# Layer-norm casts moved from ScalarE to VectorE, the recurrence's relu moved with them, and the closing feed-forward matmuls split by sequence halves

### What is the reference?

```python
def _layernorm(x, axis=-1, eps=1e-5):
    m = jnp.mean(x, axis=axis, keepdims=True)
    v = jnp.var(x, axis=axis, keepdims=True)
    return (x - m) / jnp.sqrt(v + eps)
...
# first mixer: a gated recurrence (minGRU in log space), then a layer norm of h, plus its input
    k = jnp.einsum('btd,dh->bth', x, Wz) + bz
    log_coeffs = -jax.nn.softplus(k)
    log_z = -jax.nn.softplus(-k)
    log_tilde_h = _log_g(jnp.einsum('btd,dh->bth', x, Wh) + bh)
...
# last feed-forward part
    h = jnp.einsum('btc,cd->btd', x, weight)
    h = jnp.einsum('btc,cd->btd', h, aux_weight1)
    h = jnp.einsum('btc,cd->btd', h, aux_weight2)
    return jnp.tanh(h + bias)
...
x = x + _L0_attn_ref(_layernorm(x), ...)
x = x + _L0_ffn_ref(_layernorm(x), ...)
x = x + _L1_attn_ref(_layernorm(x), ...)
x = x + _L1_ffn_ref(_layernorm(x), ...)
```

### What does the change do?

There are four parts. In `ln_stats` the branch that let ScalarE cast is taken out, and VectorE casts and squares each tile (three layer norms). In the recurrence the relu of the second gate goes from ScalarE to VectorE, as an add and a max from PSUM. The fourth layer norm streams through three slots in other memory (`XB0`), with staging tiles there too. The closing feed-forward part normalises, multiplies and evicts by halves of the sequence: each stage has sixteen groups of 16 matmuls on two PSUM banks, a half waits only for the same half of the stage before, and the output tiles are used in two pairs in place of one set of four.

```diff
-                    if stage == "sv":
-                        k.dep(["scalar"], at=at or None)
-                        def csts2(s, kk=kk, n=n, sb=sb):
-                            s.activation(sb[:, 0:512], src(kk, n), AF.Copy)
-                            s.mark()
-                        k.S(csts2)
-                        k.dep(["vector"], at=at or None)
-                        def sqv(v, kk=kk, n=n, sb=sb):
-                            v.tensor_mul(sb[:, 512:1024], src(kk, n),
-                                         src(kk, n))
-                            v.mark()
-                        k.V(sqv)
-                        k.dep(["tensor"], ["scalar", "vector"])
-                    else:
-                        k.dep(["vector"], at=at or None)
-                        def cst(v, kk=kk, n=n, sb=sb):
-                            v.tensor_copy(sb[:, 0:512], src(kk, n))
-                            v.tensor_mul(sb[:, 512:1024], src(kk, n),
-                                         src(kk, n))
-                            v.mark()
-                        k.V(cst)
-                        k.dep(["tensor"], ["vector"])
+                    k.dep(["vector"], at=at or None)
+                    def cst(v, kk=kk, n=n, sb=sb):
+                        v.tensor_copy(sb[:, 0:512], src(kk, n))
+                        v.tensor_mul(sb[:, 512:1024], src(kk, n), src(kk, n))
+                        v.mark()
+                    k.V(cst)
+                    k.dep(["tensor"], ["vector"])
...
-                            stage_free=(None, None)):
+                            stage_free=(None, None), tiles=None):
...
-                        sb = bc16(SCR[si % 2])
+                        sb = bc16(_ap(tiles[si % 2]) if tiles
+                                  else SCR[si % 2])
...
-                rt = rtmp if p == 0 else SCR[3]
                 k.dep(["scalar"], at=at)
-                def ev_s(s, m=m, n=n, sl=sl, p=p, rt=rt):
+                def ev_s(s, m=m, n=n, sl=sl, p=p):
                     s.activation(C_B[:, sl], PB[n][:], AF.Sigmoid,
                                  bias=DRV[:, m:m + 1], scale=-1.0)
                     s.activation(zrow(p)[:], PB[n][:], AF.Sigmoid,
                                  bias=SM[:, m:m + 1], scale=1.0)
                     s.activation(grow(p)[:], PB[NT + n][:], AF.Sigmoid,
                                  bias=SM[:, 8 + m:9 + m], scale=1.0)
-                    s.activation(rt[:], PB[NT + n][:], AF.Relu,
-                                 bias=SM[:, 8 + m:9 + m], scale=1.0)
                     evs_done[(m, n)] = ("scalar", s.mark())
                 k.S(ev_s)
                 k.dep(["vector"], at=tmax(evs_done[(m, n)], last_mm[(m, n)]))
-                def ev_v(v, m=m, n=n, sl=sl, p=p, ti=ti, rt=rt):
+                def ev_v(v, m=m, n=n, sl=sl, p=p, ti=ti):
+                    v.tensor_scalar(rtmp[:], PB[NT + n][:], SM[:, 8 + m:9 + m],
+                                    0.0, OP.add, OP.max)
+                    v.chain()
                     v.scalar_tensor_tensor(grow(p)[:], grow(p)[:], 0.5,
-                                           rt[:], OP.min, OP.add)
+                                           rtmp[:], OP.min, OP.add)
...
+            if th == 0:
+                wo_th0 = ("tensor", k.snap("tensor"))
...
+        XBF32 = _ap(XB0).bitcast(F32)
+        ln4ring = Ring(k, [XBF32[:, 4096:5120], XBF32[:, 5120:6144],
+                           XBF32[:, 6144:7168]],
+                       ["l40", "l41", "l42"], issue_eng="sync",
+                       free=[wo_th0, wo_th0, wo_th0])
         ln4_rows = ln_stream_stats(
             lambda kk: SP1[kk * 128:(kk + 1) * 128, :],
-            ln4_gate, EX[0], EX[1], qring, stage="sg",
-            stage_free=(("rr0", k.snap("rr0")), ("rr1", k.snap("rr1"))))
-
-        xh4_last = {}
+            ln4_gate, EX[0], EX[1], ln4ring, stage="sg",
+            stage_free=(wo_th0, wo_th0),
+            tiles=(XBF32[:, 7168:7680], XBF32[:, 7680:8192]))
+
+        xh4_tok = {}
         li4 = 0
-        for kk in range(KT):
-            for h2 in range(NCH):
+        for h2 in range(NCH):
+            for kk in range(KT):
                 slot, tok = qring.load(li4, SP1[kk * 128:(kk + 1) * 128,
                                                h2 * CH:(h2 + 1) * CH])
                 eng = "vector" if li4 % 4 != 3 else "gpsimd"
-                at = tmax(tok, ln4_rows,
-                          phaseC_T if li4 < 2 else None)
-                k.dep([eng], at=at)
+                k.dep([eng], at=tmax(tok, ln4_rows))
...
+                xh4_tok[(kk, h2)] = tok2
...
-        for m in range(8):
-            a = (m % 2) * 4
-            at = tmax(*xh4_all, ("gd_fw1", 32)) if m == 0 else None
-            k.dep(["tensor"], at=at)
-            def mm1(t, m=m, a=a):
-                bank_wait(t, [a + i for i in range(NT)])
-                for n in range(NT):
-                    sl = slice(n * NSZ, (n + 1) * NSZ)
-                    for kk in range(KT):
-                        t.matmul(PB[a + n][:], fw1_sl(kk, m), XBF[kk][:, sl],
-                                 start=(kk == 0), stop=(kk == KT - 1))
-                t.mark()
-            k.T(mm1)
-            mtok = ("tensor", k.snap("tensor"))
-            k.dep(["vector"], at=tmax(mtok))
-            def em1(v, m=m, a=a):
-                for n in range(NT):
...
-            k.V(em1)
-        ev1_all = ("vector", k.snap("vector"))
...
+        NJ = CH // 512
+        em1_tok = {}
+        for h2 in range(NCH):
+            for m in range(8):
+                bs = (m % 2) * 4 + (h2 % 2) * 2
+                at = None
+                if m == 0:
+                    at = tmax(*(xh4_tok[(kk, h2)] for kk in range(KT)),
+                              *((("gd_fw1", 32),) if h2 == 0 else ()))
+                k.dep(["tensor"], at=at)
+                def mm1(t, m=m, bs=bs, h2=h2):
+                    bank_wait(t, [bs + j for j in range(NJ)])
+                    for j in range(NJ):
+                        n = h2 * NJ + j
+                        sl = slice(n * NSZ, (n + 1) * NSZ)
+                        for kk in range(KT):
+                            t.matmul(PB[bs + j][:], fw1_sl(kk, m),
+                                     XBF[kk][:, sl], start=(kk == 0),
+                                     stop=(kk == KT - 1))
+                    t.mark()
+                k.T(mm1)
+                mtok = ("tensor", k.snap("tensor"))
+                k.dep(["vector"], at=tmax(mtok))
+                def em1(v, m=m, bs=bs, h2=h2):
+                    for j in range(NJ):
+                        n = h2 * NJ + j
+                        sl = slice(n * NSZ, (n + 1) * NSZ)
+                        v.tensor_copy(h1_sl(m)[:, sl], PB[bs + j][:])
+                    tok = ("vector", v.mark())
+                    for j in range(NJ):
+                        banks[bs + j] = tok
+                    em1_tok[(h2, m)] = tok
...
-        for m in range(8):
-            a = (m % 2) * 4
-            at = tmax(ev2_all, ("gd_fa2", 32)) if m == 0 else None
-            k.dep(["tensor"], at=at)
...
+        oi3 = 0
+        for h2 in range(NCH):
+            for m in range(8):
+                bs = (m % 2) * 4 + (h2 % 2) * 2
+                at = None
...
+                slots = []
+                for j in range(NJ):
+                    n = h2 * NJ + j
                     sl = slice(n * NSZ, (n + 1) * NSZ)
...
-                sl = slice(n * NSZ, (n + 1) * NSZ)
-                slots.append(x3ring.load(ri3 + n,
-                                         SP1[m * 128:(m + 1) * 128, sl]))
-            k.dep(["scalar"], at=tmax(mtok, *out_free))
...
+                    slots.append((ri3 + j, x3ring.load(
+                        ri3 + j, SP1[m * 128:(m + 1) * 128, sl],
+                        gates=[sp1_done[(m, n // NHH, n % NHH)]])))
+                ri3 += NJ
+                k.dep(["scalar"],
+                      at=tmax(mtok, *(out_free[(oi3 + j) % 4]
+                                      for j in range(NJ))))
+                def em3(s, m=m, bs=bs, oi3=oi3):
+                    for j in range(NJ):
+                        s.activation(out_slots[(oi3 + j) % 4], PB[bs + j][:],
+                                     AF.Tanh, bias=SM[:, 40 + m:41 + m],
+                                     scale=1.0)
+                    tok2 = ("scalar", s.mark())
+                    for j in range(NJ):
+                        banks[bs + j] = tok2
+                k.S(em3)
...
+                    osl = out_slots[(oi3 + j) % 4]
...
+                    obch = "ob%d" % ((oi3 + j) % 4)
...
+                    out_free[(oi3 + j) % 4] = (obch, k.snap(obch))
+                oi3 += NJ
```

More of the change, by code:

```diff
@@ L250, in build @@
                    "ob0", "ob1", "ob2", "ob3",
-                   "qp0", "qp1", "ar0", "ar1"):
+                   "qp0", "qp1", "ar0", "ar1", "l40", "l41", "l42"):
             k.chan(cn)
@@ L488, in build @@
```

(120 more changed lines are left out.)

### Where does the old version spend its time?

How to read it: one execution, slowest core, us unless ns; L and a number is a source line. 1 busy time by engine, 2 the same in 40 slices (tenths; PEclk the granted TensorE clock), 3 DMA queues, 4 the chain that set the end, 5 groups by cost and what they waited for, 6 DMA issues and landing times.

```text
span 2994.5 us, 18783 instructions; the slowest of 8 cores (2973.3 to 2994.5 us)
## 1 busy us (share of the span) xinstructions
PE 1342.7 (45%) x4868; PEld 483.3 (16%) x4868; DVE 1403.6 (47%) x1574; ACT 843.9 (28%) x970; POOL 270.3 (9%) x219
## 2 busy tenths in 40 slices
PE   1234442202224551689897813065135645130886
PEld 0011110000000120233333300022012211000332
DVE  1575554586688898310100116845664511015232
ACT  3514445404447630012213000034215400160003
POOL 0020000030120000100000000510120000132000
PEclk9997775555555675699999955578667767555998
DMA  7023431051013332020100192100000034823006
GB/s 184 26 87 113 120 117 57 19 135 56 0 51 107 106 106 74 2 57 13 44 28 29 30 170 91 49 8 0 21 21 1 0 92 93 152 98 112 0 8 204
DMA packets 73846, 200.98 MB, mean 67 GB/s; under 512 B 9440, under 2 KB 9440, under 8 KB 70928
## 3 DMA queue, kind: packets, MB, share of 16 engines
q1 hardware_dynamic: 59952, 165.76, 18.9%
q0 software_dynamic: 11776, 19.34, 4.4%
q10 hardware_dynamic: 2016, 14.68, 1.4%
HBM read 179.24 MB, written 39.85 MB: 73 GB/s over the span
## 4 chain that ended last, share of the span: by engine, by line
DVE 36%; PE 22%; DMA 18%; ACT 13%; issue 8%; POOL 2%; DVEq 1%; SPq 1%; ACTq 0%; POOLq 0%
PE PB L38 22%; DVE SC L38 9%; DVE X L38 9%; DMA SC<-SP 7%; DVE E L38 6%; ACT L38 6%; DVE AT L38 4%; ACT SC L38 3%; DVE H L38 3%; DVE XB L38 3%; ACT X L38 2%; DMA AT<-SP 2%; DVE MX L38 2%; DMA E<-WPRT 2%; DMA E<-SP 2%
## 5 line engine op out<-in xcount | busy, mean ns | idle before, releaser
L38 ACT ACT_TABLE_LOAD x337 | 432.4, 1283 | 2137.0 <-PE PB L38 982.6
L38 PE MATMUL PB<-XB,X 128*128 128x512 bf16 x1280 | 292.6, 388 | 150.2 <-POOL XB L38 91.2
L38 PE MATMUL PB<-XB,H 128*128 128x512 bf16 x896 | 232.0, 418 | 256.2 <-DVE X L38 151.0
L38 PE MATMUL PB<-SC,ONESB 128*128 128x512 bf16 x320 | 161.9, 608 | 335.2 <-DVE SC L38 182.2
L38 PE MATMUL PB<-E,H 128*128 128x512 bf16 x1152 | 278.9, 408 | 60.2 <-DVE X L38 41.7
L38 PE MATMUL PB<-X,H 128*128 128x512 bf16 x512 | 147.5, 459 | 324.1 <-ACT SC L38 118.0
L38 DVE TENSOR_SCALAR AT<-PB,QS,SMT 128x512 f32<-128x512 f32 x32 | 25.9, 810 | 467.1 <-PE PB L38 341.0
L38 PEld LDWEIGHTS PB<-XB,X 128*128 128x128 bf16 x1280 | 124.7, 99 | 318.5 <-issue 182.5
L38 PEld LDWEIGHTS PB<-XB,H 128*128 128x128 bf16 x896 | 90.5, 105 | 398.1 <-issue 322.1
L38 PEld LDWEIGHTS PB<-E,H 128*128 128x128 bf16 x1152 | 118.2, 104 | 220.9 <-issue 105.0
L38 PE MATMUL PB<-H,X 128*128 128x512 bf16 x512 | 120.5, 396 | 21.0 <-ACT X L38 8.0
(11 more groups left out here) (135 smaller groups left out, 1903.6 us busy)
## 6 DMA issues: line engine op xcount, KB each, us to landing
AT<-WFCT SPq DMA_DIRECT2D x32, 512.0 KB, 3.8
E<-WFCT SPq DMA_DIRECT2D x32, 512.0 KB, 4.4
SC<-WPRT SPq DMA_DIRECT2D x32, 512.0 KB, 3.5
SC<-SP SPq DMA_DIRECT2D x64, 256.0 KB, 3.6
AT<-SP SPq DMA_DIRECT2D x32, 512.0 KB, 3.7
E<-SP SPq DMA_DIRECT2D x32, 512.0 KB, 3.7
E<-SP SPq DMA_DIRECT2D x56, 256.0 KB, 5.1
X<-XT SPq DMA_DIRECT2D x2, 4096.0 KB, 29.6
```

The source lines that it names most:

```text
L38: ins = f(*args, **kw)
```

### How fast was the old version?

| | before |
|---|---|
| time, median of 3 | 3000.45 us (2998.62 to 3009.82) |
| time of the profiled execution | 2996.09 us |
| span of its slowest core | 2994.5 us (all cores: 2973.3 to 2994.5) |
| VectorE busy | 1403.6 us (47%) |
| TensorE matmul busy | 1342.7 us (45%) |
| ScalarE busy | 843.9 us (28%), of it 432.4 us in 337 table loads |
| chain that ended last, by engine | DVE 36%, PE 22%, DMA 18%, ACT 13%, issue 8% |

### What happened to the run time?

Run time went down by 2.6%.

The changed kernel takes 2927.89 us (median of 10 runs) against 3005.16 us for the kernel before, measured beside it; the ratio is 0.9737, with a 95% interval from 0.9705 to 0.977. That is 79 us faster by the ratio (0.0263 x 3005). Some executions of each kernel were slow ones, in which some of the cores show a lower clock; the ratio leaves them out, while the two medians, which lie 77.3 us apart, count them in.

A forecast was written before the change was run, and what follows sets the result against it. The prediction took ScalarE's table load, every 2.11 us per tile, to pace the three norms, with nothing else running beside them. Terms 75 - 4 + 6 + 10 + 5 - 3 = 89 us saved gave 2911 us, 8 in 10 between 2885 and 2942.

The forecast's parts named there:

- The main cause: Three changed layer norms: VectorE alone takes 1.33 us a tile instead of ScalarE's 2.11, saving about 75 us.
- The relu: Recurrence: relu leaves ScalarE, a like operation joins VectorE, most cancels; an estimated 4 us lost over eight steps.
- The streamed fourth norm: Streamed norm: three slots let casts run at ScalarE's pace instead of the load's round trip; 6 us saved.
- The first two matmul stages: Closing part: some 10 us from two groups running earlier, about 10 from two stage boundaries, less 5 for hand-offs.
- The last stage: Closing part: ScalarE's store wait goes, but residual load plus two additions take over 5 us a pair; 3 us lost.
- no overlap between VectorE and TensorE in the norms: Norms: staging buffers handed back and forth, tile still 2.1 us; with slow residual loads about 3025 us; slower chance 0.02.
- 7 us a pair for the residual loads: Last stage: residual loads cost 7 us a pair; with no overlap in the norms, about 3025 us; slower chance 0.02.

### Why was the prediction right, and where one term was not?

The forecast was 2911 us with a range from 2885 to 2942 and a faster kernel; 2927.89 us was measured, 79 us faster where 89 were forecast. The mechanism was right, and one term of the sum was mis-sized. To compare the terms, the span was cut at events that both kernels have, and each stretch is the median over the eight cores.

**The main cause: three layer norms no longer pay a table load for every tile.** The forecast said that ScalarE paced the statistics of these norms with a table load in every tile, at 2.11 us, and that VectorE alone would need about 1.33. The changed kernel's timeline shows 1.27, and the three stretches shrank by 30.3, 24.5 and 24.7 us, 79.5 against 75 forecast. Most of the extra 5 us is the start of the first norm: there ScalarE's first cast began at 47.1 us (median of the cores), behind its own small setup work and the table loads of that, whereas VectorE's begins at 43.0. With the casts alone put back on ScalarE the kernel took 3004.9 us and the gain was gone. With them on ScalarE but two tiles for each table load it took 2932.26 us, so the load per group of instructions was most of the price, not ScalarE's copy of 0.63 us. The Trainium skill says, in "ScalarE activation tables: per-element evaluation and per-set limits", section "Table sets in the compiler and the runtime", that table loads are placed per block; the counts here agree, where each group of instructions is handed over in a `blk.scalar` call of its own: 96 loads fewer for 96 cast groups and 8 more for the eight added tanh groups (337 to 249).

**The relu.** About 4 us lost were forecast, because one engine's operation is exchanged for another's on the way to each scan. The stretch of the scans grew by 4.4 us, from 255.0 to 259.4, and with the relu alone put back it was 256.1. The cores of one kernel differ among themselves by as much, but all five kernels with the relu on VectorE lie between 258.5 and 262.2.

**The streamed fourth norm.** With three slots 6 us were forecast; the stretch that holds it shrank by 6.6 us, from 834.0 to 827.4. The five other kernels with the same code showed 822.0 to 825.0, so only the sign and the rough size stand. It was not run alone, and that the third slot is the reason is not shown.

**The first two matmul stages.** The forecast had 10 us from two groups of matmuls that run before the last tile is normalised, 10 from the waits at the two boundaries between stages, less 5 for more groups: 15. The stretch up to the first tanh shrank by 19.8 us. The parts are in the trace: two groups run while tiles are still normalised, the third waits for an eviction that stands behind VectorE's normalising (19.15 us idle), and from one stage to the next only 0.47 us pass where 3.23 us and a slow start stood. But 6.5 of the 19.8 us come from the last stage's split: with that stage alone put back whole the stretch grew by as much, since its first tanh then waits for 32 matmuls and these for the whole stage before. That leaves 13.3 us for the first two stages, which were not run alone.

**The last stage: the step that failed.** The forecast saw the right chain (a pair's residual loads are issued behind the stores of the pair before, so load and additions come one after the other) but put it at a little over 5 us a pair and so at 3 us lost. It took 6.5 us a pair (103.8 us for 16), and the stage lost 24.5 us, or 18 when the 6.5 us that its split gave ahead of the first tanh are counted in. Load and hand-offs were too small in the forecast: two additions at 0.7 us leave some 3.7 us for them in a pair of a little over 5, and it gave no row for that, though the same loads took 4.9 us from issue to landing (median) in the kernel before. The load's pieces of the chain took 4.4 us on average, the issue of a store 0.34, and the rest is short hand-offs. Before, four tiles shared one such round trip, and it ran beside the wait for the stores, so VectorE never waited for a load. ScalarE's waits for the stores, which the forecast took away, became shorter but more: 14 of at most 5.4 us, 57.5 in all, against 7 of at most 7.4, 45.4 in all. With the loads issued two pairs ahead the stage took 73.9 us, VectorE's wait for them fell from 73.0 to 8.6 us, and the kernel took 2893.56 us. With this stage alone put back whole, it took 78.9 us.

The forecast had named the two things that could make the kernel slower. One, no overlap between VectorE and TensorE in the norms, did not come; the other, 7 us a pair for the residual loads, nearly did as the pace of a whole pair.

The measured sum by stretches is 79.5 - 4.4 + 6.6 + 19.8 - 24.5 = 77 us, and the whole time moved by 79. That this lies near the 89 forecast is in part luck: the stretch with the last stage came out 21.5 us worse than its term, and the norms and the stretch ahead of it 4.5 and 4.8 us better.

### What carries over to other kernels?

Where an engine's short work comes in many small groups of instructions, count the fixed instruction that each group brings along; here giving two tiles to one group shortened the three norms by 74.3 us, moving the work to another engine by 79.5. When a loop is cut into smaller steps, look for what every step pays once: here a load issued behind the stores of the step before cost its round trip, 4.4 us on average, in nearly every step, and issuing it two steps ahead took the stage from 103.8 to 73.9 us. A change can gain in one place and lose part of that in another (here 79.5 us gained in the norms and 24.5 lost in the last stage), so read the trace stretch by stretch before the sum is believed.

### What did the runs show that was not expected?

The table load is paid again although the same function was loaded by the group just before: 1283 ns on average over the 337 loads of the kernel before, and in the norms with a copy of only 0.63 us behind it. The Trainium skill's page "ScalarE: Activation LUTs", section "What ACT_TABLE_LOAD costs", gives the same 1283 ns, and 1380 ns more of drain for a switch to a different set; here, with the same function each time, the copy began 1.29 us after its load (57.14 to 58.43, in the kernel with the casts put back on ScalarE), so no such drain is seen.

The residual load of 256 KB in the last stage took from 2.93 to 5.92 us in the chain of the changed kernel, with the stores of the pair before in flight; with the loads issued two pairs ahead their median from issue to landing rose from 4.4 to 6.0 us, and the stage still became 29.9 us shorter.
